# Transposes of the mixture's totals as a stream of their own in the planned order of a decoder layer

**Trace summary.** The page is one execution under the profiler, slowest core; times in us unless marked ns, Lnnn a source line. Parts: engine busy times, 40 slices in busy tenths (PEclk is TensorE's granted clock), DMA queues, the critical chain, the costliest instruction groups (busy, mean ns, idle before and its releaser), DMA issues.

```text
span 3683.5 us, 45443 instructions
## 1 busy us (share of the span) xinstructions
PE 3313.8 (90%) x17537; PEld 2340.9 (64%) x17537; DVE 2111.8 (57%) x4050; ACT 1376.9 (37%) x2406; POOL 768.1 (21%) x633
## 2 busy tenths in 40 slices
PE   5768988899996998899999799889999979889998
PEld 4645554588874564468887455447887745447887
DVE  6555575647664666545765456564566455644554
ACT  1123534433332444443332344443333244453332
POOL 1013111123232220012233122001222213002331
PEclk8778888999998898889999789889999979889999
DMA  2011111012122210001111211101111122101221
GB/s 74 1 32 52 44 40 38 12 55 58 46 62 64 65 52 25 27 27 57 52 49 56 68 57 48 38 14 41 52 49 56 55 66 82 38 25 55 61 59 45
DMA packets 127433, 174.52 MB, mean 47 GB/s; under 512 B 20244, under 2 KB 90022, under 8 KB 127206
## 3 DMA queue, kind: packets, MB, share of 16 engines
q1 hardware_dynamic: 127218, 171.62, 16.0%
HBM read 147.42 MB, written 24.15 MB: 47 GB/s over the span
## 4 chain that ended last, share of the span: by engine, by line
PE 79%; DVE 9%; ACT 5%; issue 3%; DMA 1%; SPq 1%; POOL 0%; DVEq 0%; POOLq 0%; ACTq 0%
PE PS L1329 19%; PE PS L1343 19%; PE PS L983 9%; PE PS L1245 6%; PE PS L1223 4%; PE PS L1193 4%; DVE mx L1840 3%; ACT pt L1466 2%; PE PS L1104 2%; PE PS L1090 2%; PE PS L1066 2%; PE PS L1276 2%; PE PS L1257 1%; PE PS L1208 1%; PE PS L1094 1%
## 5 line engine op out<-in xcount | busy, mean ns | idle before, releaser
L1343 PE MATMUL PS<-mid,w 128*128 128x512 f32 x3072 | 782.1, 391 | 0.0
L1498 ACT ACTIVATE mid_in<-PS,eb 128x512 f32<-128x512 f32 x512 | 352.9, 690 | 992.9 <-PE PS L1329 992.8
L1343 PEld LDWEIGHTS PS<-mid,w 128*128 128x128 f32 x3072 | 579.8, 189 | 122.3
L1840 DVE TENSOR_REDUCE mx<-PS 128x2 f32<-128x308 f32 (+7 forms) x704 | 463.8, 702 | 275.9 <-PE PS L1197 168.7
L1466 ACT ACTIVATE pt<-PS 128x512 f32<-128x512 f32 (+4 forms) x1024 | 466.6, 524 | 396.2 <-PE PS L1223 240.1
L1987 DVE CAST mid<-mid_in 128x512 fp32r<-128x512 f32 x512 | 230.0, 449 | 572.2 <-ACT mid_in L1498 571.7
L1193 PE MATMUL PS<-keys,qs 96*128 96x154 bf16 (+4 forms) x1280 | 299.6, 332 | 130.3 <-issue 56.5
L1989 DVE TENSOR_TENSOR mid<-mid_in,mid 128x512 fp32r<-128x512 f32 x512 | 382.2, 746 | 17.6
L1223 PE MATMUL PS<-qs,keys 99*128 99x512 bf16 (+4 forms) x1024 | 317.2, 367 | 59.4 <-ACT pt L1466 33.8
L2116 POOL TENSOR_TENSOR w<-w_in,w 128x512 fp32r<-128x512 f32 x128 | 213.2, 1667 | 495.1 <-ACT w L1490 495.1
L1193 PEld LDWEIGHTS PS<-keys,qs 96*128 96x128 bf16 x1280 | 111.5, 109 | 280.1 <-issue 127.6
(11 more groups left out here) (250 smaller groups left out, 4907.5 us busy)
## 6 DMA issues: line engine op xcount, KB each, us to landing
w_in<-in_L_ffn_e_w SPq DMA_DIRECT2D x128, 256.0 KB, 2.8
w1a_in<-in_L_ffn_e_w SPq DMA_DIRECT2D x64, 256.0 KB, 2.6
w1b_in<-in_L_ffn_e_w SPq DMA_DIRECT2D x64, 256.0 KB, 3.0
keys<-k_store SPq DMA_DIRECT2D x48, 192.0 KB, 3.2
raw<-w_store SPq DMA_DIRECT2D x32, 256.0 KB, 3.7
oT<-w_store SPq DMA_DIRECT2D x32, 256.0 KB, 3.6
xq_store<-parts SPq DMA_DIRECT2D x16, 384.0 KB, 2.4
qs<-xq_store SPq DMA_DIRECT2D x32, 192.0 KB, 3.4
```

The lines of the kernel that those rows point to most:

```text
L1343: m = nc.tensor.matmul(banks(use)[:, k * BANK:(k + 1) * BANK], w2[:, f, a, k * P:(k + 1) * P], mid[:, n % (LAG + 1), bb, :], start=(f == 0 ...
L1498: nc.scalar.activation(mid_in[:, n % (LAG + 1), BANK:], PS[:, 6 + n % 2, :], ACT.Gelu, bias=eb1[:, e, f:f + 1]).then_inc(gelu_made, 1)
L1840: nc.vector.tensor_reduce(mx[:, unit(b, s, n) % 2, t, j0:j0 + per], src, AX.X, ALU.max).then_inc(evicted["dve"], 1)
```

**Timings so far.**

- time, median of 3 runs: 3690.0 us (3689.73 to 3691.75)
- the profiled execution: its time, its span: 3684.77 us, 3683.5 us
- TensorE matmuls busy: 3313.8 us, 90% of the span
- VectorE, ScalarE, GpSimd busy: 57%, 37%, 21%
- TensorE in the chain that ended last: 79%
- mean granted TensorE clock: 0.915
- L1315: TensorE's idle time ahead of the transposes: 25.8 us in 8 waits, ended by DVE L2013
- L1193: its idle time ahead of the first scores of batches 1, 2, 3: 12.1, 12.0, 6.8 us

**Computes.**

```python
x = x + scan_block(layernorm(x))                  # gated linear scan, 512 channels x 16 states
x = x + cross_attention(layernorm(x), ctx, ctx)   # 16 heads, 154 keys
x = x + block(layernorm(x))

def block(x):
    a = causal_attention(ln(x)) @ Wo + bo + x
    h2 = ln(a)
    w = softmax of the top 2 of the 8 logits h2 @ Wr + br
    mid = gelu(einsum('bsd,edf->bsef', h2, e_w1) + e_b1)     # all 8 experts, 1024 wide
    eo = einsum('bsef,efd->bsed', mid, e_w2) + e_b2
    return einsum('bse,bsed->bsd', w, eo) + a
```

**Change tried.** The item back leaves the steps of the mixture and becomes a stream, turn_back. For the first chunk it takes turns with the last three down products of the batch; for the second with the next batch's attentions, at a weight that lets it go as soon as its totals are ready by the model clock. The load of the input of batch b + 2 is listed right after the second chunk's item instead of at the start of the attentions of b + 1, and the scan of a batch waits in the plan for the item back of two batches before. What an item does is unchanged, on every engine.

```diff
@@ -150,7 +150,7 @@
         self.firsts, self.late, self.left = {}, None, iter(())
         self.rows_ready, self.pv_ready, self.stored, self.fetched = {}, {}, {}, {}
         self.done = {}
-        self.tables = NEVER
+        self.tables, self.totals_ready = NEVER, {}
 
     def add(self, *item):
         self.items.append(item)
@@ -265,6 +265,8 @@
             yield from weave(self.clock, *tracks)
 
     def mamba_head(self, b):
+        if b > 1:
+            yield 0, lambda: 0.0 if ("back", b - 2, CH - 1) in self.uses else NEVER
         self.work("dve", 2.4, "m_stats", b, 0, after=LANDED * (b == 0))
         yield 2, self.clock.at["dve"]
         done = self.work("dve", 2.6, "m_stats", b, 1)
@@ -540,8 +542,7 @@
         self.units = [(s, n) for s in (CROSS, SELF) for n in range(UNITS)]
         self.place = {"first": 0.0, "second": 0.0}
         self.done.update({(b, of): 0 for of in ("first", "rows", "second", "raw", "end")})
-        if 1 < b + 1 < B:
-            self.add("x_load", b + 1)
+
         streams = {"read": self.reads(b), "rows": self.row_stream(b), "end": self.end_stream(b),
                    "join": self.join_stream(b), "first": self.first_stream(b), "second": self.second_stream(b)}
         ready = {of: 0.0 for of in streams}
@@ -598,8 +599,7 @@
                 if m + 2 < E * CH:
                     self.add("share", b, m + 2)
                 if m // CH == E - 1:
-                    yield 0, done
-                    yield from self.through("dve", "back", b, m % CH)
+                    self.totals_ready[b, m % CH] = done
 
     def end_of_attentions(self, b):
         self.left = iter(())
@@ -623,7 +623,14 @@
             at += n
         if b + 1 < B:
             self.keys_cross(b + 1)
-        yield from self.steps(b, at, STEPS + LAG)
+        yield from weave(self.clock, (self.steps(b, at, STEPS + LAG), 2.6 * (STEPS + LAG - at)), (self.turn_back(b, 0), 2.0))
+
+    def turn_back(self, b, c):
+
+        yield 0, lambda: self.totals_ready.get((b, c), NEVER)
+        yield from self.through("dve", "back", b, c)
+        if c == CH - 1 and b + 2 < B:
+            self.add("x_load", b + 2)
 
     def after(self, b, attentions):
         for share, ready in attentions:
@@ -653,11 +660,14 @@
         run((self.mamba_tail(0), 1.0), (self.first_cross(attentions), 1.0))
         for b in range(B):
             tracks = [(self.after(b, attentions if b == 0 else self.attentions(b)), 1.0)]
+            if b > 0:
+                tracks.append((self.turn_back(b - 1, CH - 1), 1000.0))
             if b + 1 < B:
                 delay = [(8.0 if b > 0 else 0.0, 0.0)]
                 tracks.append((itertools.chain(delay, self.mamba_head(b + 1), self.mamba_tail(b + 1)), 1.0))
             run(*tracks)
             run((self.mixture_end(b), 1.0))
+        run((self.turn_back(B - 1, CH - 1), 1.0))
         return self
 
 
```

**After the run.** The kernel now needs 0.82% less time.

| | before | changed |
|---|---|---|
| median | 3689.9 us (3680.5 to 3691.8, 4 runs) | 3657.2 us (3652.0 to 3658.0, 4 runs) |
| ratio | | 0.9918 (95%: 0.989 to 0.9947) |
| profiled execution: its time, its span | 3684.77, 3683.5 | 3651.95, 3650.6 |
| TensorE busy with the same 17537 matmuls | 3313.8 us | 3297.5 us |
| mean granted clock | 0.915 | 0.921 |

By the ratio the kernel takes 30 us less (11 us either way). A second set of runs beside the same kernel before gave 0.9936 (0.992 to 0.9951), 24 us. The lines of the changed kernel are 10 higher: L1315 is L1325, L1193 is L1203, L2013 is L2023, L1840 is L1850.

The account below looks back on a forecast made before the run. The prediction took TensorE to bound the kernel where the change acts, and summed 15 + 4 (first chunk) + 6 + 3 (borders) = 28 us less, so 3662 us, 8 in 10 between 3649 and 3677.

Parts of the forecast that it names:

- The first chunk: Mixture, four times: TensorE no longer idles 3.71 us at the transposes of the totals; 15 us plus about 4 us.
- 15 us of waits: TensorE's wait of 3.71 us ahead of the first chunk's transposes, until VectorE has added the sums, goes four times.
- 4 us of slow products: Up products behind three of the four waits, 2.90 us where 1.52 is usual, go too: about 4 us more.
- The batch borders: Second chunk, three borders: query fetches issued first, scores start earlier; 3 us at each of two, about 3 at the third.
- 3 us, not 8, at each of the two borders: Borders with an input load: it leaves about 3 us later, VectorE waits, row maxima are held; 3 us each.
- The third border: Border without an input load, where the wait is 6.8 us: about 3 us less.
- The side that was feared: VectorE's later input wait delays the scan at two borders; attention costs some 10 us per batch: 3700 us; slower 0.06.
- The sum: Whole kernel: 15 + 4 + 6 + 3 = 28 us less, so 3662 us.

**Why the prediction was right in the sum, and where terms missed.**

**The main cause.** The kernel became 30 us faster (0.9918; 24 us in a second set) mainly because TensorE no longer waits, once in each of the four batches, for VectorE to add up the totals that it is to transpose, and no longer runs slow products behind that wait. With only these first-chunk transposes put two steps later, and every load and fetch in its old order, the kernel took 22 us less (0.9941, 0.9923 to 0.9959); put among the last down products of the batch, 25 us less (0.9933, 0.991 to 0.9955). With only the second chunk's transposes moved it took 5 us less, an interval from 11 less to 1 more (0.9986).

**The first chunk (forecast 15 us of waits and 4 us of slow products): right, somewhat low.** TensorE's idle time ahead of the transposes went from 25.8 us in 8 waits to 11.4 us in 4: 14 us less, as three of the waits that went were 3.71 us and the last 3.29. Behind a wait the granted clock was 0.68 of full, between the levels of 1.2 and 2.4 GHz, and an up product took 2.90 us where 1.52 is usual; in the changed kernel, which has no such wait, it is 1.00 in the same 5.4 us of the run, as these two answers of the view by stretches show (columns: stretch, its length, each engine's busy time, granted clock, DMA share, GB/s), before and changed:

```profile
1122.10:1127.50 5.40, 5.35 (x21) 4.51 (x22) 2.05 (x3) 0.69 (x1) 0.00 (x0) 0.68 0.34 104
```

```profile
1122.10:1127.50 5.40, 5.40 (x25) 4.46 (x25) 3.54 (x7) 1.38 (x2) 0.00 (x0) 1.00 0.13 38
```

The Trainium skill, in "TensorE: Matmul & The Clock Gate", section "What's actually happening", says that the slow state is the array's default and activity releases it; the clock behind 11 of the 12 such waits, in the profiles of the three kernels that have them, agrees.

The 4 us for slow products fit the up product alone behind each of three waits, 1.38 us each. The down product behind it was slow too, and in batch 1 the transposes: from the first transpose to the second up product it took 5.25, 6.05 and 5.25 us where the wait left the clock low and 3.64 us in batch 2, where it did not, so 5.6 us in all. In two other kernels with these waits all four were followed by a low clock, and the same reckoning gives 8.2 and 9.1 us. So the term is 6 to 9 us, not 4. The mixtures agree: from the first down product to the end of the last one the four together took 1658.9, 1661.9 and 1665.9 us in the three kernels with the waits (before, only the queue's order changed, only the second chunk moved) and 1636.4 to 1641.4 us in the five profiles without them. On average that is 23 us less, 14 of TensorE's idle time and 9 of its busy time with the same matmuls, where 19 were forecast.

**The batch borders (forecast 3 us at each of the two with an input load, 3 us at the third): the start was right, the worth at the two was put too high.** That the query fetches would leave behind the key fetches, that the scores would start 7 to 8 us earlier (9.1), and that the input load would leave about 3 us later (3.6) all came so. What missed is the term "3 us, not 8, at each of the two borders": the gain there was 2.5 us when the row maxima of the first unit (512 queries of one group of heads) were done, 20.6 us after the last down product against 23.1, and by the fourth unit the changed kernel was 0.3 and 0.4 us behind the kernel before. The prediction had named the reason, that the row maxima are held, but its 3 us had no working from rows. VectorE works in order: all row maxima behind the statistics of the new input move with its load, the load came 3.6 us later, and only 20 matmuls of scores were given ahead of it before TensorE had to wait. "Perfetto Trace Analysis" of the Trainium skill, section "Tensor Engine Instruction (MATMUL, LD_WEIGHTS)", calls VectorE's execution queue a strict FIFO; the trace agrees, with VectorE idle for 6.59 us at the load while scores stood in the banks and TensorE waited 8.41 us. A kernel with only the queue's order changed had its first scores as early (6.4 to 6.8 us after the last down product) and the time of before (0.9999, 0.9976 to 1.0021, from 9 us less to 8 more), so the shorter wait by itself was worth nothing that these runs can show. With half of the input loaded earlier, VectorE's wait fell to 3.44 and 3.08 us, and the fourth unit came 3.7 and 3.1 us earlier than in the changed kernel; the time (0.993 beside 0.9936) is too rough to confirm it.

**The third border was right as far as the trace goes.** It has no input load; the scores start 4.2 us earlier and the fourth unit's maxima 4.0 us, where 3 were forecast.

**The side that was feared came in part.** It was that the attentions would get some 10 us longer per batch and the time 3700 us. From the first scores to the next mixture the attentions took 458.9, 458.5 and 351.4 us, before 452.2, 457.4 and 349.7: 9.5 us more, where the scores start 22 us earlier. But the kernel with the first chunk alone moved, which has the borders of before, took 451.4, 446.5 and 350.9, and against it the attentions of the changed kernel grew by 20 us and took back nearly all of the borders' gain, 23 us. They did not take more than that, so the kernel did not get slower. The single profiles differ too much to say how much of the borders' gain is left: the kernels with old borders differ by 10 us among themselves from the last down product to the next mixture, summed over the borders.

**The sum.** 28 us were forecast, 30 and 24 measured in two sets. The first chunk was put at 19 us and brought 22 and 25; the borders were put at 9 us and brought 5, with an interval that reaches from less than nothing to 11. Two errors of opposite sign offset each other, and that the sum came so close is in part luck.

**What to carry to other kernels.**

Where an engine works in a fixed order, put one or two independent steps between a result of another engine and its first use; here 5.4 us of products hid a wait of 3.3 to 3.7 us that came back in each batch, and nothing finer was needed. Price such a wait with the slow products behind it, all of them: here 2 us more for each wait. A wait at a border of stages is worth only what is still left a few units of work later: compare the time from one common event to the fourth or so unit behind it, not the wait itself, and do so in more than one profile. When transfers are reordered in one queue, look for what now leaves later and which in-order engine stands at it.

**What the runs showed of the hardware that was not expected.**

The same wait of 3.71 us nearly always cost clock, but not always. Three kernels have it, with a last one of 3.29 us in batch 3, and behind 11 of these 12 waits the granted clock over 5.4 us was 0.51 to 0.68. The twelfth is in the kernel before, where the view by stretches shows 0.61 in batch 1 but 1.00 in batch 2:

```profile
2022.00:2029.00 7.00, 6.56 (x23) 5.57 (x24) 2.63 (x4) 0.69 (x1) 0.00 (x0) 0.61 0.34 106
```

```profile
2924.00:2931.00 7.00, 3.98 (x22) 3.50 (x23) 4.74 (x8) 0.69 (x1) 0.00 (x0) 1.00 0.21 76
```

The second stretch holds the wait itself, which ended at 2927.02; the up product behind it took 1.62 us. With only the queue's order changed, the wait of the same length in batch 2 did cost clock:

```profile
2920.47:2925.87 5.40, 5.40 (x17) 4.60 (x18) 1.36 (x2) 0.69 (x1) 0.00 (x0) 0.52 0.22 78
```
